# A state-space scan on three engines: GpSimd takes the whole first-half product, and the second half's exponential stays in PSUM

**Profiler page.** One profiled execution on the slowest core, in us unless ns is written; L12 is line 12 of the kernel. 1 busy time (PEld: TensorE's weight loads), 2 busy tenths in 40 slices (PEclk: granted clock), 3 DMA queues, 4 the chain that ended last, 5 costly groups with the idle time before them and its releaser, 6 DMA issues.

```text
span 850.5 us, 15908 instructions; the slowest of 8 cores (843.1 to 850.5 us)
## 1 busy us (share of the span) xinstructions
PE 686.2 (81%) x5054; PEld 356.0 (42%) x5138; DVE 708.3 (83%) x1578; ACT 496.8 (58%) x833; POOL 339.7 (40%) x427
## 2 busy tenths in 40 slices
PE   1714876788889898888988898888888898879898
PEld 0502321144435444444544443544444453424367
DVE  2133899999788999899999999999989997798851
ACT  1332775468373776568666677477656866445632
POOL 4051446334443447334643364334732363232210
PEclk9855897599889999999999999999999997989999
DMA  6155012510243112430153023401242015300000
GB/s 167 53 125 79 5 29 78 77 28 3 58 87 58 22 29 75 71 50 7 51 108 55 4 57 81 70 17 29 75 70 47 12 50 103 55 1 1 2 13 13
DMA packets 61907, 42.87 MB, mean 50 GB/s; under 512 B 25760, under 2 KB 57600, under 8 KB 60416
## 3 DMA queue, kind: packets, MB, share of 16 engines
q1 hardware_dynamic: 59440, 37.13, 22.8%
q10 hardware_dynamic: 1872, 4.20, 1.8%
q0 software_dynamic: 512, 0.53, 0.3%
HBM read 22.37 MB, written 19.40 MB: 49 GB/s over the span
## 4 chain that ended last, share of the span: by engine, by line
PE 39%; DVE 24%; issue 18%; ACT 8%; another core or an unknown queue 3%; DMA 2%; SPq 2%; POOL 1%; DVEq 1%; ACTq 0%; POOLq 0%
DVE HR L1105 9%; PE Y L1394 7%; DVE V L1093 6%; PE BA L1325 6%; PE DT L1374 6%; PE U L1354 5%; DVE HR L1100 4%; ACT AR L702 4%; PE FB L1298 2%; ACT L700 2%; PE BA L1298 2%; PE FB L1194 2%; PE Y L1388 1%; DMA DTR<-rows_x 1%
## 5 line engine op out<-in xcount | busy, mean ns | idle before, releaser
L702 ACT ACTIVATE AR<-DT,ACOL 128x512 f32<-128x512 f32 x510 | 321.2, 684 | 260.3 <-PE DT L1374 142.4
L645 POOL TENSOR_TENSOR V<-AR,HR 128x256 f32<-128x256 f32 x255 | 188.0, 737 | 416.4 <-DVE HR L1100 296.9
L1093 DVE TENSOR_TENSOR V<-AR,HR 128x256 f32<-128x256 f32 x510 | 295.4, 620 | 1.5 <-ACT AR L702 1.1
L1105 DVE TENSOR_TENSOR HR<-V,U 128x256 f32<-128x256 f32 (+1 forms) x512 | 259.1, 548 | 0.2
L1394 PE MATMUL Y<-HR,CS 128*32 128x256 f32 x2048 | 172.4, 410 | 0.0
L1354 PE MATMUL U<-RM,LS 18*128 18x256 bf16 x1024 | 104.2, 282 | 77.7 <-DVE HR L1105 67.7
L1374 PE MATMUL DT<-DTR,SEL 128*128 128x512 bf16 x426 | 147.1, 405 | 21.8 <-issue 12.8
L1100 DVE TENSOR_TENSOR HR<-V,U 128x256 f32<-128x256 f32 x256 | 106.4, 415 | 58.5 <-PE U L1354 56.7
L1354 PEld LDWEIGHTS U<-RM,LS 18*128 18x128 bf16 x1024 | 29.3, 93 | 177.2 <-DVE HR L1105 123.0
L1374 PEld LDWEIGHTS DT<-DTR,SEL 128*128 128x128 bf16 x510 | 32.1, 98 | 129.6 <-issue 74.4
L1394 PEld LDWEIGHTS Y<-HR,CS 128*32 128x32 f32 x2048 | 41.1, 110 | 56.5 <-issue 55.6
(11 more groups left out here) (142 smaller groups left out, 729.3 us busy)
## 6 DMA issues: line engine op xcount, KB each, us to landing
RM<-rows_x SPq DMA_DIRECT2D x64, 144.0 KB
LS<-rows_b SPq DMA_DIRECT2D x64, 72.0 KB
rows_x<-HI SPq DMA_DIRECT2D x16, 192.0 KB, 2.4
rows_x<-MID SPq DMA_DIRECT2D x16, 192.0 KB, 2.3
rows_x<-LO SPq DMA_DIRECT2D x16, 192.0 KB, 2.4
DTR<-rows_x SPq DMA_DIRECT2D x96, 32.0 KB, 6.4
W<-in_w ACTq DMA_DIRECT2D x2, 1024.0 KB, 8.0
rows_b<-HI SPq DMA_DIRECT2D x16, 96.0 KB, 2.3
```

The costliest lines, as they stand in the source:

```text
L645: tt(V[:, 0, cols], AR[:, T % A_RING, 0, cols], HR[:, (t - 1) % H_RING, 0, cols], ALU.mult).then_inc(v_pool_done, 1)
L702: return nc.scalar.activation(dst, src, func, **kw)
L1093: tt(V[:, e, cols], AR[:, T % A_RING, e, cols], HR[:, (t - 1) % H_RING, e, cols], ALU.mult).then_inc(v_done, 1)
L1105: tt(HR[:, t % H_RING, e, cols], V[:, e, cols], u_bank(T, e)[:, cols], ALU.add).then_inc(h_done, 1)
```

**Old kernel.**

| | before |
|---|---|
| median of 3 runs | 852.7 us (852.63 to 852.8) |
| profiled execution, its own time | 852.32 us |
| its span (slowest core, core 4) | 850.5 us (cores: 843.1 to 850.5) |
| granted TensorE clock, mean of cores | 0.930 to 0.939 |
| TensorE busy | 686.2 us, 81% |
| VectorE busy | 708.3 us, 83% |
| ScalarE busy | 496.8 us, 58% |
| GpSimd busy | 339.7 us, 40% |
| chain that ended last, by engine | PE 39%, DVE 24%, issue 18%, ACT 8% |

**Task.**

```python
A = -jnp.exp(A_log)                                   # 64 states
dt = jax.nn.softplus(x_conv @ W_dt.T + b_dt)          # (b, s, 256)
def step(h, inp):                                     # h: (b, 256, 64)
    dt_t, xc_t, B_t, C_t = inp
    A_bar = jnp.exp(A * dt_t[..., None])
    h = A_bar * h + xc_t[..., None] * B_t[:, None, :]
    y_t = jnp.einsum('bdn,bn->bd', h, C_t) + xc_t * Dp
    return (h, y_t)
```

**Modification.** GpSimd computes all 512 columns of the first half's V; VectorE computes the second half's. Both additions are on 512 columns. The first half's exponential goes to SBUF as before (AR, now one half wide); the second half's is written over its own argument in PSUM, and VectorE reads it there. The DT banks now go by step (T mod 2) in place of half: a bank takes the first half's dt, is read by ScalarE, takes the second half's dt, is changed in place, and is free for step T + 2 when VectorE's product is done. ScalarE issues the exponentials after the other work of a slot in place of before it, the first half's three steps ahead and the second half's two. All tables of slots were made anew. The core of the diff (semaphores that were split in two, the wait of a load, and the other tables are left out; the functions follow in the order GpSimd, ScalarE, VectorE, TensorE):

```diff
-POOL_COLS = 256
-ACT_LATE = {"xnT": 0, "xm": 3, "cv0": 3, "silu": 7, "dtx": 11, "na": 11, "e": 11, "bc": 13, "xt": 14, "hi_xb": 14,
-            "ln": 15, "mid_xb": 19, "hi_dt": 21, "mid_dt": 23}
+ACT_LATE = {"xnT": 1, "xm": 7, "cv0": 7, "silu": 8, "dtx": 9, "na": 10, "e": 10, "bc": 12, "xt": 13, "hi_xb": 14,
+            "ln": 15, "mid_xb": 19, "hi_dt": 23, "mid_dt": 24}
...
-        AR = sb("AR", [128, A_RING, HALVES, PH * D])
+        AR = sb("AR", [128, A_RING, PH * D])
...
+        def dt_bank(T):
+
+            return DT[T % len(DT)]
...
             def scan_step(m, t):
                 T = m * TU + t
-                pool.wait_ge(a_ready, exps(T, 0))
-                pool.wait_ge(h_pool_done, T)
+                pool.wait_ge(a_ready[0], T)
+                pool.wait_ge(h_done, H_CREDIT + HALVES * (T - 1) + 1)
                 stand(pool, "pool")
-                cols = slice(0, POOL_COLS)
-                tt(V[:, 0, cols], AR[:, T % A_RING, 0, cols], HR[:, (t - 1) % H_RING, 0, cols], ALU.mult).then_inc(v_pool_done, 1)
+                tt(V[:, 0], AR[:, T % A_RING], HR[:, (t - 1) % H_RING, 0], ALU.mult).then_inc(v_pool_done, 1)
...
-            def scan_step(T):
+            def exp_pool(T):
                 if T >= SEQ:
                     return
-                for e in range(HALVES):
-                    act.wait_ge(dt_ready, HALVES * T + e + 1)
-                    if T > A_RING:
-                        act.wait_ge(v_done, HALVES * (T - A_RING) + e + 1)
-                        if e == 0:
-                            act.wait_ge(v_pool_done, T - A_RING)
-                    f(AR[:, T % A_RING, e], DT[e % len(DT)][:, :], ACT.Exp, scale=ACOL[:, 0:1]).then_inc(a_ready, 1)
+                act.wait_ge(dt_ready[0], T)
+                if T > A_RING:
+                    act.wait_ge(v_pool_done, T - A_RING)
+                f(AR[:, T % A_RING], dt_bank(T)[:, :], ACT.Exp, scale=ACOL[:, 0:1]).then_inc(a_ready[0], 1)
+
+            def exp_in_place(T):
+                if T >= SEQ:
+                    return
+                act.wait_ge(dt_ready[1], T)
+                f(dt_bank(T)[:, :], dt_bank(T)[:, :], ACT.Exp, scale=ACOL[:, 0:1]).then_inc(a_ready[1], 1)
...
             for m in range(UNITS):
                 for t in range(TU):
-                    scan_step(m * TU + t + AHEAD)
                     if m:
                         for step in BACK.get(t, []):
                             step(m - 1)
...
+                    exp_in_place(m * TU + t + AHEAD)
+                    exp_pool(m * TU + t + AHEAD + 1)
...
             def scan_step(m, t):
                 T = m * TU + t
-                if T == 0:
-                    nc.vector.sem_inc(v_done, HALVES)
-                else:
-                    for e in range(HALVES):
-                        dve.wait_ge(a_ready, exps(T, e))
-                        dve.wait_ge(h_done, H_CREDIT + HALVES * (T - 1) + e + 1)
-                        cols = slice(POOL_COLS if e == 0 else 0, PH * D)
-                        tt(V[:, e, cols], AR[:, T % A_RING, e, cols], HR[:, (t - 1) % H_RING, e, cols],
-                           ALU.mult).then_inc(v_done, 1)
+                if T:
+                    dve.wait_ge(a_ready[1], T)
+                    dve.wait_ge(h_done, H_CREDIT + HALVES * T)
+                    tt(V[:, 1], dt_bank(T)[:, :], HR[:, (t - 1) % H_RING, 1], ALU.mult).then_inc(v_done, 1)
                 dve.wait_ge(y_done, T + 1)
+                dve.wait_ge(u_ready, HALVES * T + 1)
                 if T:
                     dve.wait_ge(v_pool_done, T)
-                dve.wait_ge(u_ready, HALVES * T + 1)
-                cols = slice(0, POOL_COLS)
-                tt(HR[:, t % H_RING, 0, cols], V[:, 0, cols], u_bank(T, 0)[:, cols], ALU.add).then_inc(h_pool_done, 1)
-                for e in range(HALVES):
-                    cols = slice(POOL_COLS if e == 0 else 0, PH * D)
-                    dve.wait_ge(v_done, HALVES * T + e + 1)
-                    dve.wait_ge(u_ready, HALVES * T + e + 1)
-                    tt(HR[:, t % H_RING, e, cols], V[:, e, cols], u_bank(T, e)[:, cols], ALU.add).then_inc(h_done, 1)
+                tt(HR[:, t % H_RING, 0], V[:, 0], u_bank(T, 0)[:, :], ALU.add).then_inc(h_done, 1)
+                if T:
+                    dve.wait_ge(v_done, T)
+                dve.wait_ge(u_ready, HALVES * T + 2)
+                tt(HR[:, t % H_RING, 1], V[:, 1], u_bank(T, 1)[:, :], ALU.add).then_inc(h_done, 1)
...
-                if e == 0 and (q == 0 or T == 1):
-                    pe.wait_ge(decay_rows[n % 2][h], (n // 2 + 1) * (16 * NB * PARTS))
-                if T > 1:
-                    pe.wait_ge(a_ready, exps(T, e) - len(DT))
-                elif e >= len(DT):
-                    pe.wait_ge(a_ready, exps(T, 0))
-                mm(DT[e % len(DT)][:, :], SEL[:, q, :], DTR[:, n % 2, h, PH * e:PH * (e + 1)], start=True, stop=True
-                   ).then_inc(dt_ready, 1)
+                if e == 0:
+                    if q == 0 or T == 1:
+                        pe.wait_ge(decay_rows[n % 2][h], (n // 2 + 1) * (16 * NB * PARTS))
+                    if T > len(DT):
+                        pe.wait_ge(v_done, T - len(DT))
+                else:
+                    pe.wait_ge(a_ready[0], T)
+                mm(dt_bank(T)[:, :], SEL[:, q, :], DTR[:, n % 2, h, PH * e:PH * (e + 1)], start=True, stop=True
+                   ).then_inc(dt_ready[e], 1)
...
-                    for e in range(HALVES):
-                        scan_dt(m * TU + t + AHEAD + 1, e)
+                    scan_dt(m * TU + t + AHEAD, 1)
+                    scan_dt(m * TU + t + AHEAD + 1, 0)
```

More of the change, by code:

```diff
@@ L73 @@
 }
[L81 to L86, removed]
-ACT_EARLY = {"embT": 24, "h0": 26}
@@ L88 @@
-ACT_LATE = {"xnT": 0, "xm": 3, "cv0": 3, "silu": 7, "dtx": 11, "na": 11, "e": 11, "bc": 13, "xt": 14, "hi_xb": 14,
-            "ln": 15, "mid_xb": 19, "hi_dt": 21, "mid_dt": 23}
[L90 to L98, removed]
-             "lo_dt": 25}
[L100 to L104, removed]
@@ L105 @@
-SP_NEXT = {"rows1": 5}
+PE_EARLY = {"embT": 23, "h0": 24, "xnT": 31}
+PE_LATE = {"xm0": 2, "xm1": 4, "z0": 7, "z1": 7, "dt0": 8, "dt1": 8, "bt": 9, "bc": 10, "xt": 12}
+PE_BACK = {"yT": 3, "wo0": 6, "wo1": 7, "hnT": 10, "s": 13, "hid0": 15, "hid1": 16, "hid2": 17, "hid3": 18,
+           "hid4": 19, "hid5": 20, "hid6": 22, "hid7": 22, "q": 25, "out1a": 26, "out1b": 27, "out1c": 28,
+           "out1d": 28, "out0a": 28, "out0b": 28, "out0c": 29, "out0d": 29}
+PE_HALF = {"yT": 21, "wo": 24, "hnT": 30, "s": 31}
@@ new lines @@
+ACT_EARLY = {"embT": 24, "h0": 26}
+ACT_LATE = {"xnT": 1, "xm": 7, "cv0": 7, "silu": 8, "dtx": 9, "na": 10, "e": 10, "bc": 12, "xt": 13, "hi_xb": 14,
+            "ln": 15, "mid_xb": 19, "hi_dt": 23, "mid_dt": 24}
+ACT_BACK = {"store": 4, "yT": 6, "hnT": 11, "hid0": 16, "hid1": 18, "hid2": 18, "hid3": 19, "hid4": 20, "hid5": 21,
+            "hid6": 23, "hid7": 23, "gelu": 25}
+ACT_HALF = {"yT": 24, "hnT": 31}
+DVE_EARLY = {"st1": 29, "xa": 29, "st2": 29, "xn": 30}
+DVE_LATE = {"carry": 0, "cv1": 8, "cv2": 8, "cv3": 8, "wl": 17, "dt": 20}
@@ new lines @@
+DVE_BACK = {"gate": 1, "h1": 9, "hn": 10, "columns": 13, "sm": 15, "qm": 28, "out": 31}
+DVE_HALF = {"gate": 17, "h1": 26, "hn": 30, "sm": 31}
+POOL_EARLY = {"gather": 11, "rs1": 30, "hres0": 30, "hres1": 30, "rs2": 30}
+POOL_LATE = {"w": 16, "r1_xb0": 16, "r1_xb1": 19, "cl0": 19, "cl1": 20, "lo_xb0": 23, "lo_xb1": 24, "r1_dt": 24,
+             "lo_dt": 25}
+POOL_BACK = {"rs": 10, "permute": 11}
+POOL_FILL = {"cs1": 5, "cs2": 12, "cs3": 22, "cs0": 27}
+POOL_HALF = {"rs": 28}
+SP_LATE = {"hi": 12, "mid": 12, "lo": 12, "hi_dt": 16, "mid_dt": 16, "lo_dt": 20, "rows0": 21, "decay0": 21,
+           "decay1": 21}
@@ L107 @@
+SP_NEXT = {"rows1": 7}
 LORA_SLOT = 12
@@ L232, in build @@
         decay_rows = [[sem(f"decay_rows_{par}_{h}") for h in range(T2)] for par in ("even", "odd")]
-        dt_ready = sem("dt_ready")
+        dt_ready = [sem(f"dt_ready_{e}") for e in range(HALVES)]
         lora_rows_loaded = sem("lora_rows_loaded")
@@ L237, in build @@
         u_ready = sem("u_ready")
-        a_ready = sem("a_ready")
+        a_ready = [sem(f"a_ready_{e}") for e in range(HALVES)]
         v_done = sem("v_done")
@@ L241, in build @@
         h_done = sem("h_done")
-        h_pool_done = sem("h_pool_done")
         y_done = sem("y_done")
@@ L284, in rl_count @@
             return (n + 1) * (READS * 16)
-        def exps(T, e):
-            return HALVES * (T - 1) + e + 1
+        def dt_bank(T):
+            return DT[T % len(DT)]
         def u_bank(T, e):
@@ L432, in load @@
                     elif n > 1:
-                        sp.wait_ge(dt_ready, HALVES * (n - 1) * TU)
+                        for e in range(HALVES):
+                            sp.wait_ge(dt_ready[e], (n - 1) * TU - 1)
                     for i in range(PARTS):
@@ L484, in _ @@
                 for t in range(TU):
```

(29 more changed lines are left out.)

**After the run.** New time over old: 1.0187, so slower.

The changed kernel takes 869.5 us, median of 4 runs, against 852.75 us for the kernel before beside it: 1.0187 times as long, 95% interval 1.0167 to 1.0208. The profiled execution took 870.29 us, its slowest core (core 0) 868.5 us.

The account below looks back on a forecast made before the run. The prediction took VectorE to set the 2.90 us step; the change would bring it to 2.7 us, held back by TensorE and GpSimd: 256 x 0.2 = 51 us, 852.7 - 51 = 802 us, 8 in 10 between 768 and 842.

Parts of the forecast that it names:

- VectorE's need: VectorE's five scan operations in a steady time step: their mean lengths add up to 2,757 ns and set the 2.90 us step.
- 0.7 us of relief: VectorE's scan work per step: one product dropped and two additions joined leave some 2.05 us, 0.7 us less.
- what TensorE and GpSimd would hold back: Per step: TensorE's unshrunk work of 2.55 us and GpSimd's longer product and other work keep the step at 2.7 us.
- The loop through GpSimd: GpSimd's product and VectorE's first addition form a loop, 1.45 + 0.68 us, near 2.4 us with two hand-overs.
- GpSimd's product at 1.45 us: First half's product on GpSimd, now all 512 columns: grows from 736 ns to about 1.45 us.
- VectorE's from PSUM at 0.68 us: Second half's product on VectorE, reading PSUM: costs about what the addition from PSUM does, 0.68 us in place of 0.77.
- The late exponentials: Second half's exponential on ScalarE has one step less of lead, so table loads and gelu show through; no separate size.
- The way to the other side: Product takes 1.6 us; GpSimd's own work and late exponentials add to the loop: 2.95 us a step, 865 us; slower 0.15.

**Why the prediction was wrong.**

The forecast was 802 us, faster; the time is 869.5 us, slower.

- **Where VectorE's need was taken from the group means.** The prediction added the mean lengths of VectorE's five scan operations to 2,757 ns a step, took it that VectorE so sets the mean step of 2.90 us, and counted 0.7 us of relief in it. This is the step that failed. A plain step (one with no other work in its way; read as the length that an eighth of the 255 steps do not exceed) took 2.20 us before the change: in it neighbouring operations overlap by 0.08 us, and none is held up, while the means take in the steps with other work. What VectorE alone needs for its three operations now is 2.00 us, as the run with half of GpSimd's product left out showed, so the relief was 0.2 us in a plain step, not 0.7. That the prediction, too, ended at 0.2 us a step is chance: it came there by taking off what TensorE and GpSimd would hold back.
- **The loop through GpSimd.** The prediction saw it, put it at 2.4 us (from 1.45 + 0.68 us, which is 2.13 and not 2.15, and two hand-overs), and put the step at 2.7 us, above it and below 2.90 us. The loop measures 2.26 us, so the estimate was on the high side; but what it has to be set against is the plain step of 2.20 us, and that it made longer. **GpSimd's product on all 512 columns, which takes 1.27 us and so closes a loop of 2.26 us from VectorE's first addition to the next, is the main cause**: with half of the product left out and nothing else changed, the plain step took 2.00 us, VectorE's wait for GpSimd fell from 30.1 to 5.7 us (100 to 800 us), and the kernel took 831.5 us in place of 869.5, some 21 us less than the kernel before. Step by step, 14 us of this come from the 75 steps that are plain in both, and 25 us from the other 180. In the latter the shorter product also holds up less of VectorE's other work and TensorE's clock fell less often (below), and these parts were not separated. Of the 18.5 us by which the 255 steps grew (747.5 to 766.0 us), 0.06 us a step would be 15 us; but only 95 steps of the changed kernel are below 2.30 us, so the plain steps make about 6 us of it (estimate, 95 x 0.06).
- **GpSimd's product at 1.45 us, VectorE's from PSUM at 0.68 us.** Measured: 1.27 and 0.69 us. The second was right.
- **The rest of the relief, in loaded steps.** There VectorE's spare time should have absorbed its other work. In part it did: the middle one of the 255 steps fell from 2.79 to 2.41 us. But operations of that other work wait for GpSimd's longer product, 685 to 1,472 ns for 512 columns in one operand shape, some 27 us over all groups (count times the growth of the mean, 100 to 800 us). This operation, on SBUF alone, began 0.35 us after GpSimd's product and ended 0.55 us after it:

```profile
418.06 1.28 POOL L643 TENSOR_TENSOR V<-AR,HR 128x512 f32<-128x512 f32 x1 [0.99 <-DVE HR L1098]
...
418.41 1.48 DVE L1015 SCALAR_TENSOR_TENSOR CV<-CV 128x512 f32<-128x512 f32 x1
```

  How much of the 27 us reaches the kernel's time was not separated. The Trainium skill, page "SBUF — State Buffer", section "Who interferes with whom", says that a VectorE instruction with two SBUF inputs contends with a GpSimd instruction that reads SBUF, and calls the port pair that they share an exclusive lock. The trace agrees: 1.48 us here, and with the second exponential moved to SBUF alone VectorE's product went from 688 to 1,022 ns and the kernel to 917.1 us.
- **TensorE's clock, to which the prediction gave no term.** One step of every unit of 32, its tenth (slot 9), behind the convolution, took 4.85 us in units 0 and 5 of the changed kernel's slowest core, and 6.2 to 6.5 us in units 1 to 4 and 6. From these units 3 and 5 (first a line of busy us in order PE, PEld, DVE, ACT, POOL, then the granted clock, DMA share, GB/s; then the first addition that ends the step):

```profile
396.00:398.00 2.00, 2.00 (x7) 1.55 (x6) 0.80 (x2) 1.42 (x3) 0.69 (x1) 0.50 0.00 0
399.38 0.69 DVE L1098 TENSOR_TENSOR HR<-V,U 128x512 f32<-128x512 f32 x1 [1.83 <-PE U L1351]
...
588.00:590.00 2.00, 2.00 (x12) 1.49 (x12) 1.07 (x5) 1.99 (x3) 0.69 (x1) 1.00 0.00 0
590.46 0.69 DVE L1098 TENSOR_TENSOR HR<-V,U 128x512 f32<-128x512 f32 x1
```

  Where the granted clock falls to 0.50, the lower of its two levels (1.2 GHz), TensorE brings U late and the scan waits 1.83 us. Five such steps make some 8 us of the 18.5 (estimate, the excess over 4.85 us). With half of GpSimd's product left out, this step took 4.85 us in units 1 to 6 on every core. The clock is no full account: with the convolution's chain back in its old slots this step took 3.8 us in units 1 to 6, and all 255 steps still 765.8 us.
- **The late exponentials.** The prediction feared them, and VectorE's product does wait 51.5 us for them between 100 and 800 us. They alone do not make the kernel slower than before: with half of GpSimd's product left out this wait was 61.3 us, and the kernel took 831.5 us.
- **The new tables.** The prediction gave them no term. They gain for the new scan and cost the old one a little: with the tables of before, the changed kernel took 909.4 us, and the kernel before with the new tables 858.1 us, 5 us more than with its own.
- **The way to the other side.** The prediction named 865 us, by a product of 1.6 us and GpSimd's own work inside the loop, 2.95 us a step. The time is near that, and the mean step is 3.00 us, but not by that way: the product takes 1.27 us, and the loop of product and addition, with nothing added to it, is already longer than the plain step was. That the number came close is luck. How often GpSimd's own work lengthens the loop was not measured.

**What to carry to other kernels.**

Take the need of a loop from the timeline of one undisturbed iteration, not from the sum of group means, and compare a new dependency loop with that iteration and not with the mean one. Work handed to a second engine inside a recurrence puts its own duration plus both hand-overs into the loop; once that loop is longer than the undisturbed iteration was, time freed on the first engine shortens only the iterations with other work. Where VectorE and GpSimd work side by side, look at where VectorE's operands lie before the columns are shared out.

**What the runs showed of the hardware that was not expected.**

- Beside GpSimd's product of 1.27 us, several kinds of VectorE's operations on SBUF alone were held back: the product (688 ns from PSUM, 1,022 ns on SBUF alone), SCALAR_TENSOR_TENSOR (685 to 1,472 ns), TENSOR_SCALAR (415 to 742 ns) and a copy of 48 columns (188 to 974 ns). BATCH_NORM_STATS2, on SBUF alone too, was not: begun 0.35 us after GpSimd's product it took 0.42 us. Nor were the 512-column scan operations with an operand in PSUM, 676 to 688 ns in every run.
- It works both ways: with VectorE's product on SBUF alone, GpSimd's split of 384 columns (L583) took 1,366 ns; in the kernel after, with that product from PSUM, 915 ns.
- GpSimd's product took 736 ns for 256 columns (728 ns in the changed kernel with half of it left out) and 1,274 ns for 512, so about 0.2 us of it does not grow with the columns (estimate: 2 x 736 - 1,274 = 198 ns, 182 ns with 728).
- The same step of the same core took 4.85 us where TensorE's granted clock stayed at 1.00 and 6.53 us where it fell to 0.50, with the engines' other work alike. Before the clock fell TensorE had been busy for 0.50 us of two (392 to 394 us); but in the unit in which it stayed at 1.00 it had been busy for only 0.39 us of two (585 to 587 us), so what decides between them stays open.
- With ScalarE's exponentials put ahead of its other work in a slot, TensorE was busy for 76.50 us from 400 to 500 us (87.95 us in the changed kernel), and the mean granted clock was 0.860 on the slowest core, where the changed kernel's slowest core had 0.921.
